# Two gated cross-attention and expert layers on one core: attention rewritten with 32-row and 32-column tiles on TensorE

**Trace summary.** How to read it: one execution, slowest core, us unless ns; L and a number is a source line. 1 busy time by engine, 2 the same in 40 slices (tenths; PEclk the granted TensorE clock), 3 DMA queues, 4 the chain that set the end, 5 groups by cost and what they waited for, 6 DMA issues and landing times. The chain is left out here.

```text
span 1092.8 us, 27487 instructions
## 1 busy us (share of the span) xinstructions
PE 949.8 (87%) x8376; PEld 807.5 (74%) x8377; DVE 637.3 (58%) x1874; ACT 459.5 (42%) x1088; POOL 311.3 (28%) x523
## 2 busy tenths in 40 slices
PE   4899999999999828999999999868998889819995
PEld 3678777777777627999999999736777777717774
DVE  1667777777777643323322332136999999835562
ACT  1344444444444304444454444323443444306663
POOL 3111222232222222322222222110133333236774
PEclk9999999999999958999999999957999999759998
DMA  6112211232211022111111010021122222032331
GB/s 194 52 53 88 86 61 61 67 110 66 61 61 51 21 73 67 40 35 30 37 36 38 29 33 28 5 74 38 51 70 69 69 69 57 21 102 82 102 99 38
DMA packets 57103, 66.16 MB, mean 61 GB/s; under 512 B 12894, under 2 KB 50903, under 8 KB 57056
## 3 DMA queue, kind: packets, MB, share of 16 engines
q1 hardware_dynamic: 48176, 46.77, 15.1%
q0 software_dynamic: 6816, 16.86, 4.3%
q10 hardware_dynamic: 2064, 1.98, 0.6%
HBM read 45.69 MB, written 21.72 MB: 62 GB/s over the span
## 5 line engine op out<-in xcount | busy, mean ns | idle before, releaser
L950 PEld LDWEIGHTS ps<-scratch 128*128 128x128 f32 x1560 | 186.6, 195 | 17.4 <-issue 8.3
L950 PE MATMUL ps<-scratch 128*128 128x128 f32 x1560 | 193.6, 280 | 3.9 <-ACT scratch L664 2.7
L961 PE MATMUL ps<-w2sb,scratch 128*128 x780 | 184.7, 383 | 0.5 <-ACT scratch L672 0.5
L961 PEld LDWEIGHTS ps<-w2sb,scratch 128*128 128x128 f32 x780 | 141.8, 190 | 22.7 <-issue 2.0
L672 ACT ACTIVATE scratch<-ps,b1T 128x128 f32<-128x128 f32 x390 | 109.4, 379 | 115.2 <-PE ps L961 115.2
L756 PE MATMUL ps<-scratch 128*128 128x308 f32 x384 | 125.0, 450 | 22.9 <-DVE scratch L1037 20.9
L421 POOL TENSOR_TENSOR scratch<-scratch,eps 128x1 f32<-128x1 f32 (+1 forms) x142 | 26.6, 187 | 414.3 <-DVE scratch L1017 148.0
L1321 DVE TENSOR_SCALAR scratch<-scratch 128x256 f32<-128x256 f32 x78 | 32.3, 414 | 151.8 <-PE ps L936 136.9
L781 PEld LDWEIGHTS ps<-scratch 77*64 77x64 f32 x3072 | 98.9, 139 | 27.0 <-issue 22.5
L553 ACT ACTIVATE scratch<-ps 77x512 f32<-77x512 f32 x192 | 103.3, 588 | 35.9 <-PE ps L765 34.7
L781 PE MATMUL ps<-scratch 77*64 77x17 f32 (+1 forms) x3072 | 108.8, 217 | 2.0 <-DVE scratch L1079 1.1
(11 more groups left out here) (141 smaller groups left out, 1304.7 us busy)
## 6 DMA issues: line engine op xcount, KB each, us to landing
scratch<-slot_rows SPq DMA_DIRECT2D x78, 129.0 KB, 2.1
w1sb<-in_L_ffn_w_dram SPq DMA_DIRECT2D x16, 512.0 KB
w2sb<-in_L_ffn_w_dram SPq DMA_DIRECT2D x16, 512.0 KB
xres<-in_x_dram SPq DMA_DIRECT2D x16, 256.0 KB
xres<-x_between_layers SPq DMA_DIRECT2D x16, 256.0 KB
scratch<-in_ctx_dram SPq DMA_DIRECT2D x32, 77.0 KB
w1sb<-in_L_ffn_W_dram SPq DMA_DIRECT2D x16, 128.0 KB, 2.2
w2sb<-in_L_ffn_W_dram SPq DMA_DIRECT2D x16, 128.0 KB, 2.1
```

Of the source, the lines that this page charges most:

```text
L950: ins = pe.matmul(ps[:, 2 * r + n // 4, (n % 4) * P:(n % 4 + 1) * P], w1_tile[:, k, n * P:(n + 1) * P], f_xT[:, k, :], start=(k == 0), sto ...
L961: ins = pe.matmul(ps[:, 6, 0:D], f_hT[:, k, :], flat(w2sb[:, bass.ds(e * KC + k, 1), :]), start=False, stop=(k == KC - 1))
```

**Timings so far.**

| | before |
|---|---|
| median of 3 runs | 1091.91 us (1090.69 to 1094.23) |
| profiled execution, its own time / span | 1094.92 us / 1092.8 us |
| TensorE matmul busy | 949.8 us, 87% |
| VectorE busy | 637.3 us, 58% |
| ScalarE busy | 459.5 us, 42% |
| GpSimd busy | 311.3 us, 28% |

**Task.**

```python
# x (16, 256, 256), ctx (16, 77, 256), float32; layer norm without weights
x = x + tanh(g_xattn[0]) * attention0(layernorm(x), ctx)   # 16 heads of 16, causal mask, output projection
x = x + tanh(g_ffn[0])   * experts0(layernorm(x))          # 8 experts, hidden 1024, best one, gate of the best two
x = x + tanh(g_xattn[1]) * attention1(layernorm(x), ctx)   # 8 heads of 32, additive mask, no output projection
x = x + tanh(g_ffn[1])   * experts1(layernorm(x))          # 8 experts, hidden 256, best one

def attention(q_in, ctx):            # both layers, apart from mask and output projection
    q, k, v = q_in @ wq + bq, ctx @ wk + bk, ctx @ wv + bv
    p = softmax(einsum('bshd,bzhd->bhsz', q, k) + mask)
    return einsum('bhsz,bzhd->bshd', p, v)
```

**Change tried.** All loops over batches in the attention stages are unrolled and the order of each engine's list is new. Scores are computed with 32 rows of the array at a time, four such tiles into four PSUM banks; keys are kept per pair of heads (first layer) or unmasked (second). The weighting of values and the router's logits use four tiles of 32 columns. The norm is applied on ScalarE as a scale and a bias, which GpSimd prepares. The rows of x live in a ring of ten batches. The router chooses for two batches at once. In the second layer the gate is folded into the value weights, and the residual and the mask's scaling are on GpSimd.

```diff
-        xres = sb("xres", [P, NT, ROW])
+        xres = sb("xres", [P, RB * TPB, ROW])                  # RB = 10
 # scores, TensorE, layer 0
-                def scores(b, u):
-                    for g in range(2):
-                        lhs, rhs = qT[:, u % 2, (u // 2) * P:(u // 2 + 1) * P], kbd[:, u % 2, g * GZ:(g + 1) * GZ]
-                        ins = pe.matmul(ps[:, 2 * buf + g, 0:GZ], lhs, rhs, start=True, stop=True)
+                def scores0(b, j):
+                    if j == 0:
+                        wait(pe, A["sub_done", 0], 4 * b)
+                    else:
+                        pe.wait_ge(A["add_done", 0], b + 1)
+                    for c in range(NC):
+                        for r in range(4):
+                            rows = slice(r * RT, (r + 1) * RT)     # RT = 32
+                            ins = pe.matmul(ps[:, r, c * 2 * Z:(c + 1) * 2 * Z], qT[b % 2][rows, c, j * P:(j + 1) * P],
+                                            kT[0][b % 2][rows, c, :], start=True, stop=True)
 # weighted values, TensorE
-                            for t in range(2):
-                                rows = slice(t * H64, (t + 1) * H64)
-                                ins = pe.matmul(ps[rows, 6, h * (d + 1):(h + 1) * (d + 1)], pt_sb[g][:, k, rows],
-                                                vaug[:, h * (d + 1):(h + 1) * (d + 1)], start=True, stop=True)
+                        for t in range(4):
+                            toks = slice(t * RT, (t + 1) * RT)
+                            ins = pe.matmul(ps[toks, bank, h * (d + 1):(h + 1) * (d + 1)], pt[:, s, toks],
+                                            vaug[b % 3][:, h * (d + 1):(h + 1) * (d + 1)], start=True, stop=True)
 # norm, moved from VectorE to ScalarE
-                        ins = dve.tensor_scalar(xhat[:, j, :], row(TPB * b + j), mv[:, j, 0:1], rstd[:, j:j + 1],
-                                                ALU.subtract, ALU.mult)
+                        ins = act.activation(xhat[:, j, :], xres[:, row_at(b) + j, 0:D], ACT.Identity, bias=nmr[:, j:j + 1],
+                                             scale=rstd[:, j:j + 1])
 # router's logits, TensorE
-                                ins = pe.matmul(ps[:, 2, LG0 + j * E:LG0 + (j + 1) * E], xT[:, c, j * P:(j + 1) * P], wr[:, c, :],
+                            for t in range(4):
+                                toks = slice(j * P + t * RT, j * P + (t + 1) * RT)
+                                ins = pe.matmul(ps[t * RT:(t + 1) * RT, 5, j * E:(j + 1) * E], rT[:, c, toks], wr[:, c, :],
                                                 start=(c == 0), stop=(c == NC - 1))
 # keys, VectorE, layer 0: two masked copies in place of eight
-                            out=kbd[:, c, 0:hpc * Z].rearrange("p (h z) -> p h z", h=hpc),
-                            in0=ps[:, 7, c * Z:(c + 1) * Z].unsqueeze(1).broadcast_to([P, hpc, Z]), scalar=bk[:, c:c + 1],
-                            in1=hm[:].unsqueeze(2).broadcast_to([P, hpc, Z]), op0=ALU.add, op1=ALU.mult)
+                                out=kT[0][b % 2][:, c, :].rearrange("p (h z) -> p h z", h=2),
+                                in0=ps[:, 7, c * Z:(c + 1) * Z].unsqueeze(1).broadcast_to([P, 2, Z]), scalar=bk[:, c:c + 1],
+                                in1=pairmask[:].unsqueeze(2).broadcast_to([P, 2, Z]), op0=ALU.add, op1=ALU.mult)
 # order of TensorE's list, layer 0
-                    loop(pe, NB, batch0, head=3)
+                    for b in range(-1, NB + 3):
+                        scores0(b, 0)
...
+                        turn_attn(b - 1, 0)
+                        turn_p0(b - 1, 1, (0, 1))
+                        turn_ctx(b + 1)
+                        turn_p0(b - 1, 1, (2, 3))
+                        project_out(b - 1, 0)
+                        project_kv(b + 1)
+                        weigh_v(b - 1, 1)
+                        scores0(b, 1)
+                        turn_rows(b - 2)
+                        turn_p0(b, 0, (0, 1))
+                        turn_x(b + 1)
+                        turn_attn(b - 1, 1)
+                        turn_p0(b, 0, (2, 3))
+                        project_q(b + 1)
+                        if b % 2 == 0:
+                            rank((b - 4) // 2)
+                        weigh_v(b, 0)
+                        route_logits(b - 2)
+                        project_out(b - 1, 1)
```

More of the change, by code:

```diff
@@ L41 @@
 ROW = D + 2
+RB = 10
+RT = P // 4
 HG = 4
[L43 to L47, removed]
+GT = 2 * TPB
+RK0 = TPB * E
+CT0 = RK0 + GT * E
 ATT = {
@@ L356, in _ @@
                     load_ctx(1, 0)
+                    load_mask(0)
                     rows_back(sp, 0)
-                    load_batch(1, 0, with_ctx=False)
+                    load_x(1, 0)
+                load_x(L, 1)
                 load_biases(L)
[L360 to L366, removed]
+                for b in range(NB):
+                    if b + 1 < NB:
+                        load_ctx(L, b + 1)
+                        if L == 1:
+                            load_mask(b + 1)
+                    if b + 2 < NB:
+                        load_x(L, b + 2)
+                    if b == NB - 2:
+                        sp.wait_ge(bias_split, L + 1)
                     load_weights(L, b)
@@ L380, in link @@
                 pool.wait_ge(const_chain, c[0])
[L382 to L391, removed]
+            pool.memset(ident[:], 0.0)
+            pool.memset(causal[:], 0.0)
+            pool.memset(headmask[:], 1.0)
             pool.memset(eps[:], EPS)
@@ new lines, in send_rows @@
+                def send_rows(g):
+                    if not 0 <= g < NB // 2:
+                        return
+                    pool.wait_ge(R["slot_done", L], g + 1)
+                    pool.wait_ge(ids_done, NB * L + 2 * g + 2)
+                    if L == 0:
+                        pool.wait_ge(R["gate_done", 0], g + 1)
+                    for t in range(GT):
+                        pool.indirect_dma_start(slots_dram, bass.IndirectOffsetOnAxis(ap=slot_i[:, GT * g + t:GT * g + t + 1], axis=0),
+                                                xres[:, row_at(2 * g) + t, :], None).then_inc(rows_sent[g % (RB // 2)], 16)
@@ L491, in _, with residual, scale_mask @@
-                rstd_rows(NB - 1)
-                for k in range(NB - 3, NB):
-                    scatter(k)
+                def residual(b, j):
+                    if not 0 <= b < NB:
+                        return
+                    pool.wait_ge(A["attn_done", 1], TPB * b + j + 1)
+                    t = xres[:, row_at(b) + j, 0:D]
+                    pool.tensor_tensor(t, t, attn[j], ALU.add).then_inc(A["res_done", 1], 1)
+                def scale_mask(b):
+                    if not 0 <= b < NB:
+                        return
+                    pool.wait_ge(mask_loaded[b % 2], 16 * (b // 2 + 1))
+                    wait(pool, A["add_done", 1], TPB * (b - 1))
+                    pool.tensor_scalar(maskneg[b % 2], rawmask[b % 2], -ATT[1]["mask_val"], None, ALU.mult
+                                       ).then_inc(A["mask_done", 1], 1)
@@ new lines, in _ @@
+                if L == 0:
+                    for b in range(-2, NB + 4):
+                        if b == 0:
+                            late_consts()
+                            pool.wait_ge(tanh_done, 1)
+                            pool.tensor_scalar(gated_bo[:], gated_bo[:], tg[:, 0:1], None, ALU.mult).then_inc(tgb_done, 1)
+                            pool.wait_ge(tgb_done, 1)
+                        add_bias(b - 1, 0)
+                        if b % 2 == 1:
+                            send_rows((b - 5) // 2)
+                        norm_batch(b + 2)
+                        add_bias(b - 1, 1)
+                        norm_rows(b - 1)
+                        number_rows(b + 2)
+                else:
+                    for b in range(-3, NB + 4):
+                        scale_mask(b + 2)
+                        residual(b - 1, 0)
+                        residual(b - 1, 1)
+                        norm_rows(b - 1)
+                        norm_batch(b + 3)
+                        number_rows(b + 3)
+                        if b % 2 == 1:
+                            send_rows((b - 5) // 2)
@@ new lines, in apply_rows @@
+                def apply_rows(b):
+                    if not 0 <= b < NB:
+                        return
+                    act.wait_ge(R["rstd_done", L], b + 1)
+                    wait(act, R["xT_ps", L], b)
+                    for j in range(TPB):
+                        ins = act.activation(r_x[:, j, :], xres[:, row_at(b) + j, 0:D], ACT.Identity, bias=r_nmr[:, j:j + 1],
+                                             scale=r_rstd[:, j:j + 1])
+                    ins.then_inc(R["x_done", L], 1)
@@ new lines, in pt_evac @@
+                def pt_evac(b, j, groups):
+                    if not 0 <= b < NB:
+                        return
+                    for g in groups:
```

(216 more changed lines are left out.)

915 lines of the change are left out of this document (348 added, 567 removed).

**Outcome.** New time over old: 0.9532, so faster.

The changed kernel takes 1042.12 us (median of four runs, 1036.9 to 1053.07) against 1091.3 before (median of four): 49 us faster. The ratio, 0.9532 with a 95% interval of 0.9477 to 0.9586, leaves out the run of 1053.07 us, which lay more than 1.5% above the fastest. The gain is uneven. The edges of the stages can be read from one line of each trace, the weight loads of the experts' first matmul, which the change leaves alone: where they begin and end in each layer, attention lies between.

What follows compares the result with a forecast made beforehand. TensorE was taken to bind the first layer and, after the change, alone the second. Savings of 43 us (first layer), 26 (second) and about 3 (start and drain) gave 1092 - 72 = 1020 us, range 975 to 1068.

Steps and rivals of the forecast that it cites:

- TensorE binds the first layer, and 32-row scores take 4.9 us a batch down to about 1.8: First attention stage: ends on TensorE, busy 166.58 of 180 us; scores in four side-by-side tiles save 3.1 us a batch.
- Of 3.0 us a batch 2.7 survive in the first layer, 43 us: First layer's batches: 2.7 of 3.0 us saved should survive the in-order waits, 16 x 2.7 = 43 us.
- start and drain: Ends of the attention stages: a shorter start and a longer drain give about 3 us together.
- Narrow columns cost 0.4 us a batch, as twice the records at about half the spacing: First layer's weighted values, 4.45 us a batch: records double, four narrower tiles about halve 34.8 ns spacing, +0.4 us.
- In the second layer 1.6 us a batch survive, 26 us: Second layer's batches: saving of 16 x 1.6 = 26 us, with scores shortened and weighted values slightly longer.
- scores 1.13 us for a forecast 1.1: Second layer's scores on TensorE: 2.55 us a batch become about 1.1.
- weighting 1.32 us where 2.45 was booked: Second layer's weighted values on TensorE: +0.2 us a batch on 2.25 for the narrower tiles.
- VectorE loses work, so TensorE alone binds the second layer: Second attention stage: VectorE loses norm scaling, eight-fold masked keys and half the choices, leaving TensorE alone binding.
- ScalarE's four added passes: ScalarE gains four passes of about 0.4 us a batch and has room for them.
- Narrow tiles keep 34.8 ns a record, 1125 us: Weighted values in both layers: unchanged record spacing adds 107 us against 74 from scores, about 1125 us; slower 0.10.

**Why the prediction was right in its total and wrong in its parts.**

The prediction said 1020 us, 975 to 1068; 1042.12 was measured. It had booked 43 us from the first layer and 26 from the second. The first gave 68.8 us up to its first expert matmul, the second lost 22.8 between the two layers' experts. The total fell into the range by luck: two errors had opposite signs.

*TensorE binds the first layer, and 32-row scores take 4.9 us a batch down to about 1.8.* Right, and the main cause of the gain. They take 1.87 us; with the same matmuls put on all 128 rows of the array they took 5.19 and the kernel lost 37.6 of its 49 us (that kernel mixes the heads in its scores, so only its time counts).

*Of 3.0 us a batch 2.7 survive in the first layer, 43 us.* Too low: a batch fell from 22.3 to 18.0 us, 4.3 in place of 2.7, and start and drain gave 5 us in place of 3. With the scores on the full array a batch took 20.3, so the row tiles account for 2.3 of the 4.3. The other 2 are not told apart by any run; unrolling the loops of the kernel before gave 0.4.

*Narrow columns cost 0.4 us a batch, as twice the records at about half the spacing.* Mis-sized: spacing fell from 34.8 to 10.9 ns, so the work fell from 4.45 to 2.78 us a batch. But the kernel didn't get that. TensorE ran through bursts of such records faster than its instructions arrived, and stood 1.2 us a batch with no semaphore in the way; with 64-column tiles put back in the first layer the stops vanished and the kernel took 1047.84 us, within the scatter of 1042.12.

*Unrolling* had no term. Done alone in the kernel before it gave 16.5 us (1075.02 us). It was not told apart how much of that the new kernel still has.

*In the second layer 1.6 us a batch survive, 26 us.* This is the step that failed: a batch went from 14.0 to 15.6 us. The sizes were right or better where the clock was up (scores 1.13 us for a forecast 1.1, weighting 1.32 us where 2.45 was booked), but the term followed neither the supply of instructions nor the new order of the lists. Three things ate it. First, 128 records in 1.3 us outran the instruction stream: 23.3 us of stops in the weighting and the logits behind it. Second, the projection of q moved to the end of a batch, just ahead of the scores that read it, so TensorE stood 0.98 us for ScalarE's copy in nearly every batch, 14.6 us. Third, after such stops the clock was granted at its lower level: 0.80 of full over the stage, 0.98 before, and the q projection took 3.6 us in place of 2.0. (In the first layer, with 1.2 us of stops in 18.0 us a batch, the clock stayed at 0.96.) Wider tiles alone, which removed the stops, gave 1029.67 us with the clock at 0.84; moving the projection of q between the two halves of the weighting, with nothing else changed, gave 988.69 us with the clock at 0.97, and the time between the two layers' experts went from 309.7 to 248.4 us, where the kernel before took 286.9. A new wait of 0.78 us a batch for another copy of ScalarE's, 9.3 us in all, stayed in each of these three kernels.

*VectorE loses work, so TensorE alone binds the second layer.* The relief was there: VectorE was busy 55% of that stage after, 89% before. It bought nothing there, since TensorE stood more, not less. ScalarE's four added passes took 0.59 us each, not 0.4, and ScalarE had most of the room (62% busy in the first stage); TensorE waited 7.4 us in all for the ones that norm the router's rows.

*Narrow tiles keep 34.8 ns a record, 1125 us*, the way to slower, did not come about. The way to slower that was at work in the second layer, stops and the clock behind them, was not named.

That the stops are late code is shown in three ways. All 22 stops of over 1 us in the profiled execution end 1.2 to 1.6 us after a 16 KB piece of the instruction stream has landed. They lie whole multiples of 256 instructions apart, the length of a piece. And in the second layer's weighting they go when the records are halved, and all but one go when the burst is split by 2 us of long matmuls with the code as long as before. What TensorE still waits for in the 1.2 to 1.6 us after the landing isn't shown.

**What to carry to other kernels.**

A term that shortens work on the binding engine is worth its size only if the engine stays fed: read the order of the new list for a producer that has moved next to its reader, and put long instructions between bursts of tiny ones. Small tiles that save array time also multiply instructions in less time; where a row shows idle time ended by "issue" inside a burst, wider tiles or a split burst can be faster than the quickest tile. Compare where such stops lie in the engine's list and when the pieces of its code land. Price a stop on TensorE at more than its length while the clock falls behind it: here with 64-column tiles, removing 16 us of waits gave back 33.

**What the runs showed of the hardware.**

Four 32-column tiles of 77 rows took a record every 10.3 ns in the second layer (128 in 1.32 us), two 64-column tiles one every 32 to 35 ns. The Trainium skill (TensorE: Matmul & The Clock Gate, section "Wait — 56ns, not 53.3ns?") states that start-to-start never falls below about 25 ns, however small a matmul is. This case's records, on four tiles side by side and two to each matmul of the source, fall below it, and the measurement decides.

Four 32-row tiles of 154 columns did in 1.87 us what took 5.19 us on the full array, 2.8 times as fast.

TensorE stood 1.2 to 3.4 us, mostly 1.5 to 2, in runs of matmuls of 10 ns a record without any semaphore, about once a batch in the second layer; at 32 ns a record it did not.

These stops lay at the borders of 256 instructions, 16 KB of code. A piece took 0.9 to 1.7 us to move, and TensorE went on 2.2 to 3.2 us after the piece had started, so code has to be on its way that long before it is needed.
